# An audio tower on one core: paired-precision matmuls merged into wide ones, the bias through TensorE

## The chip, the cores and the metric

The kernel runs on one core of a Trainium2 chip. The metric is the device time of one execution in microseconds (us), lower is better; a run's value is the median of its executions.

## The reference, cut to what matters

```python
# x: (64, 256, 128)
idx = jnp.arange(n_patches)[:, None] * 8 + jnp.arange(16)[None, :]       # 31 patches of 16 samples
patches = x[:, idx, :].transpose(0, 1, 3, 2).reshape(B, 31, 128 * 16)
y = jnp.einsum('bnk,dk->bnd', patches, W) + b                             # width 192: "embedding"
y = (y - mu) * rsqrt(var + 1e-5) * gamma + beta
...
xn = layernorm(...) ; zxbcdt = xn @ W_in                                  # state space block
xBC = silu(conv4(xBC)); dt = softplus(dt_raw + dt_bias)
h = h * decay[..., None, None] + (dt * x)[..., None] * B ; y = h . C      # scan over 31 steps
g = rmsnorm((y + D * xh) * silu(z)) * rms_w ; h1 = g @ W_out + residuals
...
scores = softmax(mean(x) @ Wg.T); one expert of 3 per sequence
h = gelu(x @ W1[e] + b1[e]); y = h @ W2[e] + b2[e]; out = h1 + score * y  # 192 -> 768 -> 192
```

## The kernel before

Stage one goes over the 64 sequences in 16 tiles of 4 sequences (124 tokens on the partitions); a group `g` is two tiles (`j` = 0, 1), so there are 8 groups. The five engines each run an instruction list written out by hand, a function `body(g)` for g = 0 to 10: it embeds group g, projects and convolves group g-1, mixes group g-2 and finishes group g-3. The first bodies are unrolled, three or four of them are a loop. There is no scheduler: each list is executed in order, and the engines meet only through counting semaphores (`wait_ge`, `need`). `Steps.settle` makes an engine wait for its own last instruction of a chain.

The products are made in float32r from two halves, high and low: high x high + high x low + low x high. For the embedding (`embed`) the weights lie in `WT[:, t, 0:384]`, columns 0 to 191 the high half and 192 to 383 the low half of tap t; `xTh` and `xTl` are the transposed samples. A tile has 16 taps and 3 matmuls of 192 columns for each, all summed in `bE[0:124, 0:192]`, one PSUM bank that both tiles of a group use in turn: the next `embed` waits for `v_emb`, the read of the bank. On VectorE `embedding(q, j, 0)` adds the bias `tokb` (192 values broadcast to 124 partitions by a DMA) and writes `emb`; two more steps take its statistics, GpSimd (`root_a`, `scale`, `root_b`) makes the roots and scales, VectorE (`norm_a`, `norm_b`) normalises to `h0` and `xc`, and TensorE transposes `xc` (`turn_norms`). On TensorE tile 1 of a group is embedded in four pieces between the projections (`project`).

The tile 1 embedding on VectorE stands behind the convolutions and the softplus steps of the group before; ScalarE there does `silu(2)`, `silu(3)`, then the exponent `dec`, which GpSimd needs for `deceye`, which TensorE's `prepare` needs (L1467) as the second product of the next body. GpSimd's `dteye` (L897) follows VectorE's `dt` (L1222).

At the start SyncE issues the weight loads, two x tiles, `W_in` and then 17 loads of constants, which all count on `c_const`. VectorE waits for all 17 before `alogc`, and so before everything of `body(0)`; TensorE waits for none of them.

Stage two takes 18 expert tiles. Per tile: GpSimd gathers rows (`L426`, three tiles ahead), VectorE normalises (`bb`) and prepares `resid`, TensorE transposes (L624), multiplies up (L614, 12 matmuls of 384 columns), ScalarE applies Gelu, TensorE transposes (L654), ScalarE and VectorE split into `hTh` and `hTl`, TensorE multiplies down (L640 to L644, 6 chunks of 3 matmuls of 192 columns, in `eD[p]`), VectorE's `fin` computes `res` = product x weight + `resid` and GpSimd scatters it (`L437`).

## Time and profile before

| | us |
|---|---|
| median of 3 runs | 392.44 (391.38 to 394.78) |
| the profiled execution | 390.18 |
| its span, first to last instruction | 388.0 |
| TensorE busy | 329.8 (85%) |
| VectorE busy | 242.0 (62%) |
| ScalarE busy | 173.3 (45%) |
| GpSimd busy | 197.1 (51%) |

Mean granted TensorE clock: 0.899 of full speed. Busy time of TensorE is a union of instructions that overlap, so the distance between two starts is read, not the length of one row. Stage one lasts until about 250 us, the choice of experts until about 287 us, and stage two until the end.

### The profile page before, as it was taken

Reading aid. Unit: us, or ns where it says so; the run is one execution under the profiler, and the core shown is the slowest. Engines: PE = TensorE matmul, PEld = TensorE weight load, DVE = VectorE, ACT = ScalarE, POOL = GpSimd, SP = SyncE. Lnnn points to the kernel's source line nnn. Section 1 sums busy time; section 2 is a strip of 40 time slices with the busy share of each in tenths; the row PEclk is TensorE's granted clock in tenths of the full one; section 3 lists DMA queues with packets and bytes.
Section 4 is the critical chain, followed back from the end, with each engine's and each line's share of the span. In section 5 each row is a group of like instructions: output and inputs, shape, how many; then the busy total and the mean of one; then the engine's idle time right before and its main releaser. Section 6 shows DMA issues by size and latency. Waiting matters only on the chain.

```text
span 388.0 us, 8936 instructions
## 1 busy us (share of the span) xinstructions
PE 329.8 (85%) x2600; PEld 314.9 (81%) x2601; DVE 242.0 (62%) x724; ACT 173.3 (45%) x373; POOL 197.1 (51%) x353
## 2 busy tenths in 40 slices
PE   2849997999999999999999699572149999999992
PEld 2849897999999989999999599472039999999992
DVE  1705587979979977879799765615225544554531
ACT  1702465675764755847637446000024443344430
POOL 2003537558558476486594711300354676767533
PEclk9987999999999989999999755765559999999998
DMA  7731114041050320410200000000111111111000
GB/s 206 197 108 57 57 35 144 2 122 57 23 175 3 96 101 5 128 63 10 77 3 26 4 13 16 2 18 10 39 32 32 34 40 40 32 28 35 20 19 21
DMA packets 16618, 20.64 MB, mean 53 GB/s; under 512 B 7047, under 2 KB 12821, under 8 KB 16397
## 3 DMA queue, kind: packets, MB, share of 16 engines
q1 hardware_dynamic: 12556, 17.15, 14.8%
q0 software_dynamic: 4032, 3.12, 3.3%
q8 instruction: 16, 0.26, 0.3%
q14 instruction: 14, 0.11, 0.1%
HBM read 16.83 MB, written 3.25 MB: 52 GB/s over the span
## 4 chain that ended last, share of the span: by engine, by line
PE 51%; DVE 15%; POOL 9%; DMA 9%; issue 8%; SPq 5%; ACT 1%; POOLq 1%; DVEq 0%
PE bank L614 10%; DMA hid<-hrow 6%; PE bank L1449 5%; PE bank L1396 4%; PE bank L1400 3%; PE bank L1398 3%; DVE acc L1241 3%; PE bank L640 3%; PE bank L642 3%; PE bank L644 3%; PE bank L654 3%; SPq L714 3%; PE bank L1515 2%; PE bank L1488 2%; PE bank L1381 2%
## 5 line engine op out<-in xcount | busy, mean ns | idle before, releaser
L1396 PE MATMUL bank<-WT,xTh 128*124 128x192 f32 x256 | 71.7, 280 | 0.0
L1398 PE MATMUL bank<-WT,xTh 128*124 128x192 f32 x256 | 70.4, 275 | 0.0
L1400 PE MATMUL bank<-WT,xTl 128*124 128x192 f32 x256 | 70.4, 275 | 0.0
L1396 PEld LDWEIGHTS bank<-WT,xTh 128*124 128x124 f32 x256 | 49.4, 193 | 0.0
L1398 PEld LDWEIGHTS bank<-WT,xTh 128*124 128x124 f32 x256 | 49.3, 193 | 0.0
L1400 PEld LDWEIGHTS bank<-WT,xTl 128*124 128x124 f32 x256 | 49.1, 192 | 0.0
L1241 DVE SCALAR_TENSOR_TENSOR acc<-taps,cw,acc 128x240 f32<-128x240 f32 (+2 forms) x96 | 44.5, 464 | 3.9 <-ACT acc L978 3.9
L1449 PE MATMUL bank<-xnh,WIh 96*128 96x248 f32 x112 | 33.7, 301 | 0.0
L1449 PE MATMUL bank<-xnl,WIh 96*128 96x248 f32 x112 | 33.0, 295 | 0.0
L1449 PE MATMUL bank<-xnh,WIl 96*128 96x248 f32 x112 | 32.9, 294 | 0.0
L426 POOL DMA_INDIRECT rows<-hid,idg x18 | 26.2, 1456 | 11.9 <-issue 11.9
L640 PE MATMUL bank<-W2s,hTh 128*124 x108 | 29.6, 274 | 2.4 <-DVE hTl L578 1.7
L437 POOL DMA_INDIRECT out<-res,ids x18 | 24.6, 1367 | 13.4 <-issue 13.4
L472 ACT ACTIVATE hTh<-bank 128x372 fp32r<-128x372 f32 x36 | 15.3, 478 | 32.4 <-PE bank L654 32.4
L642 PE MATMUL bank<-W2s,hTh 128*124 x108 | 29.4, 272 | 0.0
L644 PE MATMUL bank<-W2s,hTl 128*124 x108 | 29.2, 270 | 0.0
L614 PE MATMUL bank<-W1h,bTh 96*124 x72 | 28.1, 390 | 0.5 <-issue 0.5
L457 ACT ACTIVATE hg<-bank 124x384 f32<-124x384 f32 x36 | 17.7, 492 | 20.3 <-PE bank L614 20.3
L1381 PE MATMUL bank<-ident,xraw 128*128 128x128 f32 x128 | 19.8, 305 | 7.5 <-DVE xTl L1063 7.5
L614 PE MATMUL bank<-W1h,bTl 96*124 x72 | 25.0, 347 | 0.0
L614 PE MATMUL bank<-W1l,bTh 96*124 x72 | 24.9, 346 | 0.0
L1381 PEld LDWEIGHTS bank<-ident,xraw 128*128 128x128 f32 x128 | 16.4, 160 | 9.2 <-DMA xraw<-in_x 6.4
(193 smaller groups left out, 922.7 us busy)
## 6 DMA issues: line engine op xcount, KB each, us to landing
xraw<-in_x SPq DMA_DIRECT2D x16, 512.0 KB, 4.8
w1raw<-in_L_ffn_W SPq DMA_DIRECT2D x6, 288.0 KB
w2raw<-in_L_ffn_W SPq DMA_DIRECT2D x6, 288.0 KB, 4.7
wtraw<-in_L_tok_W SPq DMA_DIRECT2D x2, 768.0 KB, 7.1
hid<-hrow SPq DMA_DIRECT2D x16, 94.0 KB
wiraw<-in_L_attn_W_in SPq DMA_DIRECT2D x1, 676.5 KB, 11.8
CT<-BC SPq DMA_DIRECT2D x8, 62.0 KB, 4.9
woraw<-in_L_attn_W_out SPq DMA_DIRECT2D x1, 288.0 KB
```

Source lines behind the costliest of these rows:

```text
L426: gp.indirect_dma_start(out=rows[:, p, :], out_offset=None, in_=hid, in_offset=bass.IndirectOffsetOnAxis(ap=idg[:, p:p + 1], axis=0), boun ...
L437: gp.indirect_dma_start(out=out_rows, out_offset=bass.IndirectOffsetOnAxis(ap=ids[:, p:p + 1], axis=0), in_=res[:, p, :], in_offset=None, ...
L614: last = te.matmul(eU[f][0:T, 0:FH], a[0:k, par, c * T:(c + 1) * T], b[0:k, w], start=(n == 0), stop=(n == 5))
L640: te.matmul(eD[p][0:T, 0:DM], hTh[:, p, c * T:(c + 1) * T], high, start=(c == 0), stop=False)
L642: te.matmul(eD[p][0:T, 0:DM], hTh[:, p, c * T:(c + 1) * T], rest, start=False, stop=False)
L644: last = te.matmul(eD[p][0:T, 0:DM], hTl[:, p, c * T:(c + 1) * T], high, start=False, stop=(c == FC - 1))
L1241: st.did(ve.scalar_tensor_tensor(a[:, :, back * SB:T], p[:, :, 0:T - back * SB], cw[:, i, TAPS - 1 - back:TAPS - back], a[:, :, back * SB: ...
L1381: last = te.transpose(bT[h][:, r * 128:(r + 1) * 128], xraw[:, j, (4 * h + r) * F:(4 * h + r + 1) * F], ident[:, :])
L1396: te.matmul(bE[0:T, 0:DM], hi[:, t % ST, w], WT[:, t, 0:DM], start=(t == 0), stop=False)
L1398: te.matmul(bE[0:T, 0:DM], hi[:, t % ST, w], WT[:, t, DM:2 * DM], start=False, stop=False)
L1400: last = te.matmul(bE[0:T, 0:DM], lo[:, t % ST, w], WT[:, t, 0:DM], start=False, stop=(t == PL - 1))
L1449: last = te.matmul(bIn[i][:, 0:T2], w[:, c, col:col + 128], a[:, c, :], start=(n == 0), stop=(n == 5))
```

## The change

The two products with the high half of the samples become one matmul of 384 columns (`WT[:, t, :]`); its columns 0 to 191 collect high x high, columns 192 to 383 high x low and, by a second matmul of 192 columns, low x high. Per tap two matmuls stand for three; the expert's down projection is changed alike. So a sum lies in two halves of a bank. For the embedding ScalarE copies the half of the columns 192 to 383 to `emb` (`embedding_low`), and VectorE adds the other half to it. For the down projection VectorE runs two chained operations. The bias is no longer added by VectorE: a matmul of a row of ones (`ones_row`) with `bias_row` (its high and low half side by side) opens each tile's sum. `tokb` is loaded as one row; ScalarE and VectorE make `bias_row` from it behind their wait for `c_const`, and the first `embed` waits for it (`v_bias`).

```diff
-        tokb = sb("tokb", [T, DM])
+        tokb = sb("tokb", [1, DM])
+        bias_row = sb("bias_row", [1, 2 * DM], F32R)
+        ones_row = sb("ones_row", [1, T], F32R)
...
-                    pool.wait_ge(v_fin, i + 1)
+                    pool.wait_ge(v_fin, 2 * i + 2)
...
+                st = Steps(dve, v_fin, 2, i)
+                for half, base in ((0, resid[:, ds(i, 1), :]), (1, res[:, p:p + 1, :])):
+                    if half:
+                        st.settle()
+                    st.did(ve.scalar_tensor_tensor(
+                        res[:, p:p + 1, :],
+                        eD[p][0:T, half * DM:(half + 1) * DM].rearrange("p (a d) -> p a d", a=1),
+                        wt[:, ds(i, 1)], base, ALU.mult, ALU.add))
...
+                    def rest(c):
+                        te.matmul(eD[p][0:T, DM:2 * DM], hTl[:, p, c * T:(c + 1) * T],
+                                  W2s[:, ds(e_down * FC + c, 1), 0:DM].rearrange("p a d -> p (a d)"),
+                                  start=False, stop=False, skip_group_check=True)
                     for c in range(FC):
-                        te.matmul(eD[p][0:T, 0:DM], hTh[:, p, c * T:(c + 1) * T], high,
-                                  start=(c == 0), stop=False)
-                        te.matmul(eD[p][0:T, 0:DM], hTh[:, p, c * T:(c + 1) * T], rest,
-                                  start=False, stop=False)
-                        last = te.matmul(eD[p][0:T, 0:DM], hTl[:, p, c * T:(c + 1) * T], high,
-                                         start=False, stop=(c == FC - 1))
+                        if c > 0:
+                            rest(c)
+                        last = te.matmul(eD[p][0:T, 0:2 * DM], hTh[:, p, c * T:(c + 1) * T],
+                                         W2s[:, ds(e_down * FC + c, 1), :].rearrange("p a d -> p (a d)"),
+                                         start=(c == 0), stop=(c == FC - 1), skip_group_check=True)
+                        if c == 0:
+                            rest(c)
...
+            sp.dma_start(tokb[:, :], tok_b.partition_broadcast(1)).then_inc(c_const, 16)
...
+            def embedding_low(q, j):
+                act.wait_ge(t_emb, 2 * q + j + 1)
+                need(act, v_ln[j], VLN * (q - 1) + VLN_H0)
+                ac.activation(emb[:, j, :], bE[0:T, DM:2 * DM], ACT.Copy).then_inc(a_emb, 1)
...
             act.wait_ge(c_const, 16 * CONSTS)
+            ac.activation(bias_row[:, 0:DM], tokb[:, :], ACT.Copy).then_inc(a_bias, 1)
...
+            ve.tensor_copy(ones_row[:, :], ones[0:1, 0:T]).then_inc(v_bias, 1)
...
-                    dve.wait_ge(t_emb, 2 * q + j + 1)
+                    dve.wait_ge(a_emb, 2 * q + j + 1)
                     need(dve, p_ln[j], LNP * (q - 1) + LNP_RS0)
-                    st.did(ve.tensor_tensor(emb[:, j, :], bE[0:T, 0:DM], tokb[:, :], ALU.add))
+                    st.did(ve.tensor_tensor(emb[:, j, :], bE[0:T, 0:DM], emb[:, j, :], ALU.add))
...
             dve.wait_ge(c_const, 16 * CONSTS)
+            dve.wait_ge(a_bias, 1)
+            ve.tensor_tensor(bias_row[:, DM:2 * DM], tokb[:, :], bias_row[:, 0:DM].bitcast(F32), ALU.subtract)\
+              .then_inc(v_bias, 1)
...
                 if isinstance(k, int) and k == 0:
                     pe.wait_ge(v_wt, PL // 2)
+                    pe.wait_ge(v_bias, 2)
...
+                if taps[0] == 0:
+                    te.matmul(bE[0:T, 0:2 * DM], ones_row[:, :], bias_row[:, :], start=True, stop=False,
+                              skip_group_check=True)
                 for t in range(*taps):
-                    te.matmul(bE[0:T, 0:DM], hi[:, t % ST, w], WT[:, t, 0:DM],
-                              start=(t == 0), stop=False)
-                    te.matmul(bE[0:T, 0:DM], hi[:, t % ST, w], WT[:, t, DM:2 * DM],
-                              start=False, stop=False)
-                    last = te.matmul(bE[0:T, 0:DM], lo[:, t % ST, w], WT[:, t, 0:DM],
-                                     start=False, stop=(t == PL - 1))
+                    te.matmul(bE[0:T, DM:2 * DM], lo[:, t % ST, w], WT[:, t, 0:DM],
+                              start=False, stop=False, skip_group_check=True)
+                    last = te.matmul(bE[0:T, 0:2 * DM], hi[:, t % ST, w], WT[:, t, :],
+                                     start=False, stop=(t == PL - 1), skip_group_check=True)
```

On VectorE at the start, between the wait for the constants and the first embedding, this stood before (names: `alogc`, `WO` and `rate` are small constants, `xTl` the low half of the samples; in brackets the semaphores waited for):

```order
L1349 TENSOR_SCALAR alogc<-alog 124x6 [waits c_const]
L1351 TENSOR_SCALAR WO<-woraw,rmsw 128x192 x3
L1354 TENSOR_SCALAR rate<-expa 124x6 [waits a_expa]
L1063 TENSOR_TENSOR xTl<-bank,xTh 128x512 [waits v_wo,v_wi,a_xh,a_wi,t_wt]
L1063 TENSOR_TENSOR xTl<-bank,xTh 128x512 [waits a_xh]
L1083 TENSOR_TENSOR emb<-bank,tokb 124x192 [waits t_emb]
```

And now:

```order
L1375 TENSOR_TENSOR bias_row<-tokb,bias_row 1x192 [waits a_bias,c_const]
L1377 TENSOR_SCALAR alogc<-alog 124x6
L1379 TENSOR_SCALAR WO<-woraw,rmsw 128x192 x3
L1382 TENSOR_SCALAR rate<-expa 124x6 [waits a_expa]
L1088 TENSOR_TENSOR xTl<-bank,xTh 128x512 [waits v_wo,v_wi,a_xh,a_wi,t_wt]
L1088 TENSOR_TENSOR xTl<-bank,xTh 128x512 [waits a_xh]
L1108 TENSOR_TENSOR emb<-bank,emb 124x192 [waits a_emb]
```

The low half of the bias row is made first behind the constants, and the embedding waits for ScalarE (`a_emb`) in place of TensorE (`t_emb`).

On TensorE the first embedding begins like this before (`ident` with `xraw` is the transposition of samples):

```order
L1381 MATMUL bank<-ident,xraw 128x128 [waits v_xl]
L1381 MATMUL bank<-ident,xraw 128x128 x3
L1396 MATMUL bank<-WT,xTh 124x192 [waits v_xl,v_wt]
L1398 MATMUL bank<-WT,xTh 124x192
```

And now:

```order
L1409 MATMUL bank<-ident,xraw 128x128 [waits v_xl]
L1409 MATMUL bank<-ident,xraw 128x128 x3
L1423 MATMUL bank<-bias_row,ones_row 124x384 [waits v_xl,v_bias,v_wt]
L1428 MATMUL bank<-WT,xTl 124x192
L1430 MATMUL bank<-WT,xTh 124x384
```

The first product now also waits for the bias row (`v_bias`).

On ScalarE the end of a body, from the last two Silus to the exponent `dec`, before:

```order
L995 ACTIVATE zs<-bank 128x248 [waits t_in] x2
L989 ACTIVATE xs<-acc 128x248 [waits v_cv] x2
L1016 ACT_TABLE_LOAD
L1016 ACTIVATE dec<-dtA 124x12 [waits v_sp]
L930 ACTIVATE skip<-h,rs 124x192 [waits p_ln0]
```

And now:

```order
L1015 ACTIVATE zs<-bank 128x248 [waits t_in] x2
L1009 ACTIVATE xs<-acc 128x248 [waits v_cv] x2
L949 ACTIVATE emb<-bank 124x192 [waits v_ln1,t_emb]
L1039 ACT_TABLE_LOAD
L1039 ACTIVATE dec<-dtA 124x12 [waits v_sp]
L942 ACTIVATE skip<-h,rs 124x192 [waits p_ln0]
```

The copy of the low half stands behind both Silus and ahead of the table load for the exponent.

## Rows read from the trace of the kernel before

**Rows 1.** Busy time in one stretch: window, PE, PEld, DVE, ACT, POOL, granted clock, DMA

```profile
150.00:180.00 30.00, 30.00 (x274) 29.08 (x274) 26.00 (x82) 19.01 (x43) 18.44 (x32) 1.00 0.21 64
```

**Rows 2.** Timeline of TensorE at the start: start, length, engine, line, operation, idle before

```profile
17.32 0.51 PE L1396 MATMUL bank<-WT,xTh 128*124 128x192 f32 x1
...
30.07 1.94 PE L1381 MATMUL bank<-ident,xraw 128*128 128x128 f32 x8 [6.27 <-DVE xTl L1063]
31.66 0.51 PE L1396 MATMUL bank<-WT,xTh 128*124 128x192 f32 x1
```

**Rows 3.** The chain that ended last, in the first 62 us: start, length, what

```profile
4.71 4.75 SPq L714
...
21.33 6.71 DMA WgT<-in_L_ffn_Wg
...
32.17 0.21 PE bank L1398
...
37.85 0.37 DVE emb L1083
...
44.10 0.61 PE bank L1413 x4
```

**Rows 4.** Busy time in one stretch at the start, columns as in rows 1

```profile
32.00:34.00 2.00, 2.00 (x16) 2.00 (x15) 1.65 (x3) 0.60 (x1) 0.75 (x2) 0.70 0.32 98
```

**Rows 5.** Timeline of TensorE in stage two, up and down projection, full clock

```profile
309.06 0.33 PE L614 MATMUL bank<-W1l,bTh 96*124 x1
...
309.93 0.38 PE L624 MATMUL bank<-ident,bb 124*96 124x124 f32 x2
...
311.40 0.27 PE L644 MATMUL bank<-W2s,hTl 128*124 x1
...
312.91 0.28 PE L642 MATMUL bank<-W2s,hTh 128*124 x1
```

**Rows 6.** Timeline of VectorE: the first embedding, and both of one later body

```profile
30.43 0.35 DVE L1083 TENSOR_TENSOR emb<-bank,tokb 124x192 f32<-124x192 f32 x1
...
173.00 0.36 DVE L1083 TENSOR_TENSOR emb<-bank,tokb 124x192 f32<-124x192 f32 x1 [0.43 <-PE bank L1400]
...
188.47 0.35 DVE L1083 TENSOR_TENSOR emb<-bank,tokb 124x192 f32<-124x192 f32 x1
188.73 0.73 DVE L1226 TENSOR_TENSOR dtA<-dt,rate 124x12 f32<-124x12 f32 x1
```

**Rows 7.** Timeline of ScalarE, end of the same body

```profile
188.29 0.41 ACT L989 ACTIVATE xs<-acc 128x248 f32<-128x248 f32 x1 [1.03 <-DVE acc L1241]
188.72 1.28 ACT L1016 ACT_TABLE_LOAD   x1
```

**Rows 8.** Timeline of GpSimd in the same body

```profile
172.62 1.82 POOL L849 TENSOR_TENSOR W1l<-w1raw,W1h 97x768 f32 x1
...
188.63 0.81 POOL L897 TENSOR_TENSOR dteye<-eye,dt 124x372 f32<-124x372 f32 x1 [2.75 <-DVE dt L1222]
...
190.88 0.80 POOL L905 TENSOR_TENSOR deceye<-eye,dec 124x372 f32<-124x372 f32 x1
```

**Rows 9.** Waits of VectorE from 60 to 215 us: us in total, times, longest

```profile
DVE emb L1083 <- PE bank L1400: 2.3, 3, 1.6
```

**Rows 10.** Timeline of GpSimd in stage two: gathers

```profile
302.85 1.43 POOL L426 DMA_INDIRECT rows<-hid,idg  x1 [0.69 <-issue]
...
308.00 1.43 POOL L426 DMA_INDIRECT rows<-hid,idg  x1 [0.69 <-issue]
...
359.59 1.56 POOL L426 DMA_INDIRECT rows<-hid,idg  x1 [0.69 <-issue]
```

**Rows 11.** Timeline of VectorE in stage two: the last tile's rows, the last result

```profile
363.20 0.57 DVE L564 TENSOR_SCALAR bb<-rows 124x192 f32<-124x192 f32 x1 [0.97 <-DMA rows<-hid,idg]
...
382.24 0.42 DVE L548 SCALAR_TENSOR_TENSOR res<-bank,wt,resid 124x192 f32<-124x192 f32 x1 [2.40 <-PE bank L644]
```

**Rows 12.** Timeline of TensorE: the last tile's transposition

```profile
365.71 0.38 PE L624 MATMUL bank<-ident,bb 124*96 124x124 f32 x2
```

More of the change, by code:

```diff
@@ L286, in audio_tower @@
         a_expa = sem("a_expa")
+        a_bias = sem("a_bias")
+        a_emb = sem("a_emb")
+        v_bias = sem("v_bias")
         t_wt = sem("t_wt")
@@ L547, in fin @@
                 need(dve, c_s[p], 16 * turns(i, p))
-                ve.scalar_tensor_tensor(res[:, p:p + 1, :],
-                                        eD[p][0:T, 0:DM].rearrange("p (a d) -> p a d", a=1),
-                                        wt[:, ds(i, 1)], resid[:, ds(i, 1), :], ALU.mult, ALU.add)\
-                  .then_inc(v_fin, 1)
+                st = Steps(dve, v_fin, 2, i)
[6 more added lines that the diff above has]
+                        wt[:, ds(i, 1)], base, ALU.mult, ALU.add))
             def at(s, par):
@@ L634, in at @@
                     pe.wait_ge(v_hl, 2 * i + 2)
-                    need(pe, v_fin, i - 1)
-                    for c in range(FC):
-                        row = W2s[:, ds(e_down * FC + c, 1), :]
-                        high = row[:, :, 0:DM].rearrange("p a d -> p (a d)")
-                        rest = row[:, :, DM:2 * DM].rearrange("p a d -> p (a d)")
-                        te.matmul(eD[p][0:T, 0:DM], hTh[:, p, c * T:(c + 1) * T], high,
-                                  start=(c == 0), stop=False)
-                        te.matmul(eD[p][0:T, 0:DM], hTh[:, p, c * T:(c + 1) * T], rest,
-                                  start=False, stop=False)
-                        last = te.matmul(eD[p][0:T, 0:DM], hTl[:, p, c * T:(c + 1) * T], high,
-                                         start=False, stop=(c == FC - 1))
+                    need(pe, v_fin, 2 * (i - 1))
+                    def rest(c):
+                        te.matmul(eD[p][0:T, DM:2 * DM], hTl[:, p, c * T:(c + 1) * T],
+                                  W2s[:, ds(e_down * FC + c, 1), 0:DM].rearrange("p a d -> p (a d)"),
+                                  start=False, stop=False, skip_group_check=True)
+                    for c in range(FC):
+                        if c > 0:
[5 more added lines that the diff above has]
+                            rest(c)
                     last.then_inc(t_dn, 1)
@@ L711, in _ @@
             sp.dma_start(wiraw[:, :, :], W_in.rearrange("(c p) k -> p c k", p=DH)).then_inc(c_wi, 16)
-            for dst, src in ((tokb, tok_b), (gamma, tok_gamma), (beta, tok_beta), (dtb, dt_bias),
-                             (alog, A_log)):
+            sp.dma_start(tokb[:, :], tok_b.partition_broadcast(1)).then_inc(c_const, 16)
+            for dst, src in ((gamma, tok_gamma), (beta, tok_beta), (dtb, dt_bias), (alog, A_log)):
                 sp.dma_start(dst[:, :], src.partition_broadcast(T)).then_inc(c_const, 16)
@@ L947, in body @@
                       .then_inc(a_w1, 1)
+                if live(g):
+                    embedding_low(g, 0)
                 if live(g - 1):
@@ L1013, in body @@
                     silu(3)
+                if live(g):
+                    embedding_low(g, 1)
+                if live(g - 1):
                     act.wait_ge(v_sp, SP * q + SP)
```

## The prediction

> **What bounds the kernel now.** The first view to read is the busy time by stretches. In the middle of stage one TensorE is busy without a gap, VectorE 26.00 of 30 us, GpSimd 18.44 [rows 1]. That looks like a kernel bound by TensorE, and the change takes work from TensorE. But a full TensorE says only that it is never late by much, not that the others have room. So the second view is who waits for whom. VectorE, which runs in order through everything else, waited for the embedding on TensorE only 3 times between 60 and 215 us, 2.3 us in total, 1.6 of it in one body [rows 9]; its other waits are round trips to GpSimd, which TensorE does not touch. VectorE is therefore nearly as much the bound as TensorE: if TensorE were infinitely fast, stage one would win about those 2.3 us, plus a little where ScalarE waits for projections.
>
> The third view is the chain at the start. The first embedding starts at 17.32 us, long before the constants are there [rows 2]; the last constant (`WgT`) lands at 21.33 + 6.71 = 28.04, and only then VectorE goes on [rows 3]. Afterwards TensorE stood idle for 6.27 us until VectorE had split the second tile [rows 2]. So the first embedding, some 6 us of work, is free today.
>
> In stage two TensorE is full as well, and beside it GpSimd issues a gather every 308.00 - 302.85 = 5.15 us [rows 10], waiting for nothing but its own issue.
>
> **TensorE's part.** The starts are counted, not the lengths. Narrow (192 columns): from 311.40 to 312.91 are 14 matmuls, 0.108 us each. Wide (384 columns): from 309.06 to 309.93 five, 0.174 us each [rows 5]. A tap costs 3 x 0.108 = 0.324 us now, and 0.174 + 0.108 = 0.282 after, 0.042 less. Bounds: the load of a narrow one's weights can hide beneath the wide one, 0.16 + 0.107 = 0.267 at best; at worst 0.30. A tile: 16 x 0.282 + 0.174 for the bias row = 4.69 us against 16 x 0.324 = 5.18; over 16 tiles TensorE is relieved of 7.9 us. In stage two 6 x 0.042 = 0.25 us per tile, 4.5 us over 18. Taken for gain as they stand, these would be 12.4 us, 3%. The next three parts say what reaches the end.
>
> By the Trainium skill (TensorE: Matmul & The Clock Gate, section Back-to-back issue gap) pairs of load and matmul sustain about 81 ns at 128 columns and 131 ns at 512. An estimate between them gives 0.089 and 0.114 us, a tap of 0.20 for 0.27, and the sum below would end about 1 us lower. The rows 5 of this case (0.108 and 0.174) speak against that.
>
> **The start: 4.0 us slower.** Now the first product waits for the bias row, and that for all constants: 28.04, then ScalarE's copy of one row and VectorE's subtraction. No row shows these; the nearest, 0.35 for 192 columns on VectorE [rows 6], is their upper end with hand-over, 0.2 the lower. TensorE starts at about 28.95 instead of 17.32. It has been idle for 11 us, and I take its clock to be at half, as it was after the idle stretch before 30.07: there a narrow matmul took 0.21, twice 0.108 [rows 3], and the mean granted clock was still 0.70 from 32 to 34 [rows 4]. What that cost there: half of the 1.59 us of transposition (30.07 to 31.66 [rows 2]) and 6.0 - 5.2 in the embedding behind it, 1.6 together. With the same loss the first embedding takes 4.69 + 1.6 = 6.3 and ends at 35.2. Then the hand-over 0.2, ScalarE's copy about 0.35 (0.41 is the row for 248 columns [rows 7]) and 0.1, so VectorE adds at 35.85 where it did at 30.43 [rows 6], 5.4 us later. The second embedding starts at 36.3 instead of 31.66 and takes 4.7 instead of 6.0, since TensorE hardly rests before it: done at 41.0 instead of 37.7, and at VectorE, with the copy, 3.7 us later than the 37.85 of rows 3. VectorE's own chain from tile 0 to tile 1 gives the upper end, 5.4, of which 0.5 comes back where it waited for x. I take 4.5 for the arrival at `turn_norms` (44.10 [rows 3]); from there a chain of handovers runs without slack into the bodies, so it stays. Against it stands the load of `tokb`, one row instead of 124: SyncE stood 4.75 us in a later issue of the same kind [rows 3], so the constants may come earlier, between 0 and 1.5 us; I take 0.5. Sum: +4.0, ends +2.2 and +5.4.
>
> **The bodies of stage one: 1.4 us faster.** Of the 7.9 us only VectorE's waits come back, up to 2.3 [rows 9]; the one of 1.6 shrinks by some 0.6, since TensorE was slow there for its clock and stays so; the others vanish, and about 0.5 where ScalarE waits. ScalarE's copy of 0.35 is new on the way to VectorE, but for tile 0 TensorE is 0.5 earlier, which covers it. For tile 1 the copy stands behind the last Silu (188.29, 0.41 long): it starts at about 188.6, VectorE adds at 189.0 instead of 188.47 [rows 6, 7], 0.5 later in seven bodies, 3.7 us if it passed on. What hides it: the next operation, `dtA`, took 0.73 us for 12 elements, from 188.73 to 189.46, until GpSimd's `dteye` (188.63 + 0.81 = 189.44) was done [rows 6, 8]. An addition out of PSUM is not held up by GpSimd: the one at 173.00 took 0.36 beside a GpSimd operation of 1.82 [rows 6, 8]. So the addition falls into time in which `dtA` stood anyhow, and ends about 189.35, ahead of 189.46. I let 0.05 per body through, 0.3 in all. `dec` moves 0.35 behind, its table load ended at 190.0 [rows 7]; `deceye` starts at 190.88, so it is still in time. The bias row on TensorE lies beneath VectorE. Sum: -1.7 + 0.3 = -1.4, ends -3 and +3.7.
>
> **Stage two: 1.5 us faster.** The last gather is issued at 359.59, its rows are normalised by 363.20 + 0.57 = 363.77, and TensorE takes them at 365.71 [rows 10 to 12]: 1.9 us of slack. TensorE would save 14 x 0.25 = 3.5 us until there, but GpSimd does not come faster, and its first scatter waits for `fin`, now two operations of 0.42 [rows 11] and a hand-over, 0.45 us later. So 1.4 us are won until there, or 0.9 if the longer `fin` holds up scatters by a little. Behind it three down projections save 0.25 each and the last result costs 0.48 more, on the path: -0.3. Together -1.5, ends -2.5 and +0.5.
>
> **Sum.** +4.0 - 1.4 - 1.5 = +1.1 us. The profiled execution, 390.2 (2.2 around the span of 388.0), would become 391.3; it lies 2.3 below the median 392.44, and against that I forecast **393.5**.
>
> **Rivals.** *The copy is not hidden* (16%): the addition itself, or `dtA` behind it, is held until GpSimd is done. For it: VectorE is nearly the bound, and each 0.5 in its list passes on. Against it: rows 6 and 8 at 173.00. Seven bodies at 0.5: 3.5 us more, 397. It decides from 0.45 per body. *The clock falls* (10%): TensorE now idles about 1 us per body before L1467, and a dip costs: in the body where the embedding waited 1.6 us, TensorE lost about that [rows 9]. If each of five bodies had one, +8, 401. The idle stretch of 6.27 at the start did bring the low clock [rows 2, 3]; 1 us is far from that. *TensorE does bound* (14%): VectorE's list has more air than its waits show, and 7.9 + 4.5 less the start's 4.0 arrive in good part, -5 to -8: 386. For it: TensorE 30.00 of 30 [rows 1]. Against it: rows 9. *The start costs nothing* (5%): the constants land much earlier, as SyncE's queue is freed: 389.5. The forecast itself keeps 55%.
>
> **Numbers.** About 1%, 3.9 us, is what a measurement of this kernel tells from no change. The forecast's own range is 390.5 to 396.5. The range reaches from 388.5, into the faster rivals, to 398.5, above the copy rival; beyond are the clock rival and most of the TensorE one, about 2 in 10. Faster by over 1% (below 388.5): 0.13; slower (above 396.4): the copy and the clock rival and a tail of the forecast, 0.27; the rest 0.60.
>
> **What the profile would show.** The first embedding matmul at 28.7 to 29.2 and `turn_norms` (44.10 before) at 47 to 49. Wide and narrow starts 0.17 and 0.11 apart. The distance between tile 1 additions on VectorE within 0.3 us of before, `dtA` behind it short (under 0.3). TensorE waiting for `deceye` about 1 us per body. In stage two the last gather at its old distance from the first, and GpSimd without waits between. The forecast would be wrong if the embedding's weights of the first tile did not wait, or if VectorE's additions were followed by a long `dtA` all the same.

## The result and the profile after

| | before | after |
|---|---|---|
| median, us | 391.91 (389.03 to 394.78, 4 runs) | 400.47 (397.35 to 402.55, 4 runs) |
| the profiled execution | 390.18 | 399.71 |
| its span | 388.0 | 398.0 |
| mean granted TensorE clock | 0.899 | 0.870 |

The ratio is 1.0235, with an interval of 1.0182 to 1.0289: 9 us slower, outside the forecast range of 388.5 to 398.5. Some executions of a kernel take over 1% longer than its fastest; the ratios leave them out, and two traces below are of such executions: that of two products for a tap, and that of the 52 matmuls at the start.

**Where the time went.** One event that every body has dates the difference: TensorE's product with `deceye` (L1467 before, L1497 after), the second product of each body from `body(2)` on. Its starts, numbered from the first such product, beside four other events:

| | turn_norms, tile 0 | 1st `deceye` | 2nd | 7th | first gather | last scatter |
|---|---|---|---|---|---|---|
| before | 44.10 | 61.29 | 86.49 | 216.94 | 279.68 | 383.98 |
| after | 47.55 | 65.76 | 93.83 | 223.39 | 288.64 | 394.00 |
| difference | +3.45 | +4.47 | +7.34 | +6.45 | +8.96 | +10.02 |

So there are four losses: 3.45 at the start; 3.9 more until the 2nd `deceye`; 2.5 in the last bodies and the choice of experts; 1.1 in stage two. The middle bodies lose nothing, and 0.9 even comes back there. The views of each follow.

TensorE's timeline at the start, as [rows 2] of before (start, length, engine, line, operation, idle before):

```profile
27.62 0.65 PE L1423 MATMUL bank<-bias_row,ones_row 1*124 1x384 f32 x1 [10.70 <-issue]
...
28.89 0.36 PE L1428 MATMUL bank<-WT,xTl 128*124 128x192 f32 x1
...
29.41 0.36 PE L1428 MATMUL bank<-WT,xTl 128*124 128x192 f32 x1
...
31.97 0.25 PE L1428 MATMUL bank<-WT,xTl 128*124 128x192 f32 x1
...
32.25 0.25 PE L1428 MATMUL bank<-WT,xTl 128*124 128x192 f32 x1
```

The first product comes at 27.62 for 17.32, behind 10.7 us of idle time. The row names no releaser; ScalarE's row shows what it waited for, the bias row, made behind the last constant (`WgT`), and VectorE's half of it ends at 27.52:

```profile
26.71 0.36 ACT L1052 ACTIVATE bias_row<-tokb 1x192 fp32r<-1x192 f32 x1 [8.53 <-DMA WgT<-in_L_ffn_Wg]
```

A tap takes 0.52 us at first and 0.28 later: half clock, then full clock. That is the forecast 0.282.

The chain that ended last, as [rows 3] (start, length, what):

```profile
34.77 0.34 ACT emb L949
35.14 0.37 DVE emb L1108
...
41.41 0.28 DVE emb L1108
...
47.55 0.61 PE bank L1443 x4
...
52.83 2.56 PE bank L1479 x12
55.55 0.36 PE bank L1430
56.47 1.39 PE bank L1479 x12
```

The first addition of VectorE comes at 35.14 (30.43 before), and `turn_norms` at 47.55. Behind it stands what the forecast didn't have: twelve projection matmuls take 2.56 us, and the same twelve 1.39 a little later. The granted clock shows why. Busy time by stretches, as [rows 1] (window, TensorE, its weight loads, VectorE, ScalarE, GpSimd, granted clock, DMA), first of the kernel before:

```profile
52.00:56.00 4.00, 4.00 (x38) 4.00 (x38) 3.44 (x16) 3.94 (x9) 2.36 (x6) 1.00 0.00 0
66.00:72.00 6.00, 6.00 (x68) 5.66 (x67) 5.55 (x10) 3.14 (x6) 5.84 (x8) 1.00 0.00 0
227.00:243.00 16.00, 16.00 (x79) 15.98 (x79) 8.65 (x32) 9.33 (x21) 1.63 (x2) 0.55 0.06 17
243.00:255.00 12.00, 7.49 (x49) 6.48 (x49) 7.57 (x20) 1.69 (x3) 3.83 (x4) 0.72 0.02 6
```

and the same stretches after, with the middle of stage one:

```profile
52.00:56.00 4.00, 4.00 (x21) 4.00 (x20) 1.68 (x6) 1.40 (x4) 1.18 (x2) 0.57 0.01 2
66.00:72.00 6.00, 6.00 (x21) 4.69 (x21) 4.83 (x9) 2.28 (x4) 4.54 (x8) 0.50 0.29 104
150.00:180.00 30.00, 29.43 (x243) 27.66 (x243) 25.86 (x80) 17.81 (x39) 21.06 (x34) 1.00 0.21 63
227.00:243.00 16.00, 14.27 (x77) 13.60 (x78) 12.10 (x42) 8.35 (x19) 4.34 (x7) 0.50 0.05 14
243.00:255.00 12.00, 11.84 (x47) 10.52 (x45) 3.47 (x10) 3.73 (x9) 2.31 (x3) 0.50 0.02 6
```

In this execution of the kernel before, the clock was full in the first two stretches; after, it is at or near half (0.50 is 1.2 of 2.4 GHz). What stands ahead of the second one, in TensorE's timeline after:

```profile
65.76 1.34 PE L1497 MATMUL bank<-deceye,same 124*124 124x372 f32 x2 [1.78 <-POOL deceye L917]
68.32 0.68 PE L1423 MATMUL bank<-bias_row,ones_row 1*124 1x384 f32 x1
```

A wait of 1.78 us, then half the clock, and the embedding from 68.32 takes some 7.0 us where it takes 5.0 in later bodies. In the last bodies the low clock was there before the change, and now lasts longer.

The middle of stage one. Here is the place at which the forecast hid ScalarE's copy, all engines in one timeline, as [rows 6 to 8]:

```profile
168.60 0.41 ACT L1009 ACTIVATE xs<-acc 128x248 f32<-128x248 f32 x1 [1.03 <-DVE acc L1266]
...
168.92 0.31 ACT L949 ACTIVATE emb<-bank 124x192 f32<-124x192 f32 x1
168.93 0.81 POOL L909 TENSOR_TENSOR dteye<-eye,dt 124x372 f32<-124x372 f32 x1 [2.74 <-DVE dt L1247]
169.25 1.28 ACT L1039 ACT_TABLE_LOAD   x1
169.26 0.36 DVE L1108 TENSOR_TENSOR emb<-bank,emb 124x192 f32<-124x192 f32 x1 [0.41 <-ACT emb L949]
169.54 0.23 DVE L1251 TENSOR_TENSOR dtA<-dt,rate 124x12 f32<-124x12 f32 x1
```

VectorE waits 0.41 for the copy, adds in 0.36 beside GpSimd's `dteye`, and `dtA` shrinks from 0.73 [rows 6] to 0.23. The copy is hidden, as forecast. The addition takes only one input from SBUF and isn't slowed: it took 0.35 [rows 6] and 0.37 at the start too. `dtA` takes two, and both times it ended 0.02 to 0.03 us behind `dteye`, whenever it had begun. The Trainium skill (SBUF — State Buffer, section Who interferes with whom) has it so: a VectorE instruction with two inputs in SBUF contends with a GpSimd instruction that reads SBUF, one with a single SBUF input doesn't; these rows agree.

Who waits for whom from 60 to 215 us, as [rows 9] (us in total, times, longest), one row for VectorE and one for TensorE:

```profile
DVE emb L1108 <- ACT emb L949: 6.8, 12, 2.8
```

```profile
PE bank L1497 <- POOL deceye L917: 3.8, 5, 1.8
```

From the 2nd to the 7th `deceye` the bodies take 129.56 us after and 130.45 before. The body of before in which VectorE waited 1.6 us for TensorE (4th to 5th `deceye`, 27.47 us, 26.17 after) makes the difference; each of the others is within 0.3 us of its counterpart. So the middle bodies are neither faster nor slower for the change.

Stage two, GpSimd's timeline, as [rows 10]:

```profile
328.53 1.42 POOL L431 DMA_INDIRECT rows<-hid,idg  x1 [0.68 <-issue]
329.96 0.19 POOL L438 COPY ids<-idx 124x1 uint32 x1
330.33 0.18 POOL L699 TENSOR_TENSOR idle<-idle 1x1 f32<-1x1 f32 x1 [0.17 <-POOL ids L438]
331.23 1.37 POOL L442 DMA_INDIRECT out<-res,ids  x1 [0.72 <-issue]
...
333.76 1.45 POOL L431 DMA_INDIRECT rows<-hid,idg  x1 [0.69 <-issue]
```

against the same two small operations before:

```profile
319.70 0.19 POOL L433 COPY ids<-idx 124x1 uint32 x1
319.98 0.19 POOL L687 TENSOR_TENSOR idle<-idle 1x1 f32<-1x1 f32 x1
```

The gathers lie 5.23 us apart, 5.13 before. The difference stands between the copy of the indices and the small operation that GpSimd places between its wait and its scatter: 0.37 for 0.28. Over the eleven distances behind the seventh gather that makes 0.8 us. Another 0.9 lies in one distance, from the sixth gather to the seventh (7.69 for 6.79); it is between 6.9 and 10.1 in the runs below and isn't assigned. The five distances ahead of it have the remaining 0.2. From the last gather to the last scatter the kernel is 0.9 faster (24.39 to 23.49): there VectorE waits for TensorE, and the shorter down projection arrives. The runs below agree, with 24.1 to 24.9 for the narrow down projection and 23.2 to 23.7 for the wide one. The sum is +1.06.

How the last tile's rows are taken up (VectorE, then TensorE), as [rows 11, 12]:

```profile
373.90 0.64 DVE L573 TENSOR_SCALAR bb<-rows 124x192 f32<-124x192 f32 x1 [1.00 <-DMA rows<-hid,idg]
...
376.23 0.38 PE L633 MATMUL bank<-ident,bb 124*96 124x124 f32 x2
```

The rows are ready at 374.54, and TensorE takes them 1.7 us later, where it was 1.9 before.

### The profile page after: what moved, and what is told of

It is laid out like the page before. It is cut to its first block, busy times and chain, and to the rows that moved or that the text cites. A ratio compares the mean times of both kernels' runs of the same rounds, so it can differ in the third digit from the quotient of the medians.

```text
span 398.0 us, 8191 instructions
## 1 busy us (share of the span) xinstructions
PE 331.0 (83%) x2252; PEld 306.7 (77%) x2253; DVE 243.7 (61%) x744; ACT 177.7 (45%) x390; POOL 196.7 (49%) x353
## 4 chain that ended last, share of the span: by engine, by line
PE 26%; POOL 21%; issue 19%; DVE 15%; DMA 12%; POOLq 2%; ACT 2%; DVEq 1%; SPq 0%; ACTq 0%
DMA hid<-hrow 6%; PE bank L1430 5%; PE bank L1479 5%; DMA rows<-hid,idg 4%; POOL rows L431 3%; PE bank L1428 3%; DVE acc L1266 2%; POOL out L442 2%; DMA wtraw<-in_L_tok_W 2%; PE bank L653 2%; POOL rs L843 2%; POOL mix L879 2%; PE bank L1545 2%; POOL h L828 1%; POOL h L827 1%
## 5 line engine op out<-in xcount | busy, mean ns | idle before, releaser
L1430 PE MATMUL bank<-WT,xTh 128*124 128x384 f32 x256 | 78.8, 369 | 0.0
L1428 PE MATMUL bank<-WT,xTl 128*124 128x192 f32 x256 | 68.1, 266 | 0.0
L1430 PEld LDWEIGHTS bank<-WT,xTh 128*124 128x124 f32 x256 | 49.4, 193 | 0.0
L653 PE MATMUL bank<-W2s,hTh 128*124 x108 | 34.0, 364 | 4.7 <-DVE hTl L587 4.6
L573 DVE TENSOR_SCALAR bb<-rows 124x192 f32<-124x192 f32 x18 | 7.6, 423 | 33.2 <-DMA rows<-hid,idg 33.2
L653 PEld LDWEIGHTS bank<-W2s,hTh 128*124 128x124 f32 x108 | 20.0, 185 | 8.2 <-issue 8.1
L646 PE MATMUL bank<-W2s,hTl 128*124 x108 | 24.6, 255 | 0.0
L818 POOL TENSOR_TENSOR rs<-mv,eps 124x1 f32<-124x1 f32 x16 | 3.0, 190 | 42.0 <-DVE mv L1113 42.0
L1479 PEld LDWEIGHTS bank<-xnl,WIh 96*128 96x128 f32 x112 | 23.7, 212 | 0.0
L1479 PEld LDWEIGHTS bank<-xnh,WIh 96*128 96x128 f32 x112 | 23.7, 212 | 0.0
```

Of the source, the lines that this page charges most:

```text
L646: te.matmul(eD[p][0:T, DM:2 * DM], hTl[:, p, c * T:(c + 1) * T], W2s[:, ds(e_down * FC + c, 1), 0:DM].rearrange("p a d -> p (a d)"), start ...
L653: last = te.matmul(eD[p][0:T, 0:2 * DM], hTh[:, p, c * T:(c + 1) * T], W2s[:, ds(e_down * FC + c, 1), :].rearrange("p a d -> p (a d)"), st ...
L1428: te.matmul(bE[0:T, DM:2 * DM], lo[:, t % ST, w], WT[:, t, 0:DM], start=False, stop=False, skip_group_check=True)
L1430: last = te.matmul(bE[0:T, 0:2 * DM], hi[:, t % ST, w], WT[:, t, :], start=False, stop=(t == PL - 1), skip_group_check=True)
L1479: last = te.matmul(bIn[i][:, 0:T2], w[:, c, col:col + 128], a[:, c, :], start=(n == 0), stop=(n == 5))
```

## Experiments

Each run is compared with the kernel before on the same chip, and the ratio is given with its interval.

**The bias product last.** In the changed kernel the bias product closes the sum instead of opening it.

```diff
-                if taps[0] == 0:
-                    te.matmul(bE[0:T, 0:2 * DM], ones_row[:, :], bias_row[:, :], start=True, ...)
...
                 if taps[1] == PL:
+                    if isinstance(k, int) and k == 0:
+                        pe.wait_ge(v_bias, 2)
+                    last = te.matmul(bE[0:T, 0:2 * DM], ones_row[:, :], bias_row[:, :], start=False, ...)
```

> The changed kernel with one edit: the bias product closes each tile's sum instead of opening it, so only that product waits for the bias row, and the first tile's 32 other products run before the constants land. Theory A (the start costs what the profile after shows, and the rest follows from it): the first embedding matmul starts near 17.3 us, the first turn_norms is back from 47.55 to about 44.3, and the time falls by 3.3 us or more against the changed kernel's 400.5, to 394 to 397; ratio to before 1.005 to 1.013. Theory B (the loss between 50 and 76 us is from a lower TensorE clock because TensorE now has less to do, not from the late start): turn_norms comes back, but the stretches of half clock between 50 and 76 us stay, and the ratio stays at 1.015 or above.

Measured: 393.14, ratio 1.0019 (0.9984 to 1.0055). TensorE's timeline:

```profile
16.59 0.42 PE L1427 MATMUL bank<-WT,xTh 128*124 128x384 f32 x1
...
27.44 0.68 PE L1435 MATMUL bank<-bias_row,ones_row 1*124 1x384 f32 x1 [6.08 <-DVE bias_row L1375]
...
44.18 0.60 PE L1447 MATMUL bank<-ident,xc 124*96 124x124 f32 x4 [0.64 <-DVE xc L1142]
```

The embedding is done early again, only one product waits for the bias row, and `turn_norms` is back at 44.18. The time is better than either theory expected. Everything else of the change is in this kernel, and together it costs nothing that can be told from zero: about 8 of the 9 us come from the first product's wait, with what follows from it.

**The halves of the change.** The first run has the changed embedding with the old down projection and last sum, the second the reverse.

> The changed embedding (wide matmuls, bias row, ScalarE's copy) with the down projection and fin of the kernel before. By the profiles stage one and the choice of experts carry +9.0 us of the +10.0 and stage two +1.1. Theory A: 399 to 400, ratio 1.018 to 1.022, the distance from first gather to the end as in the kernel before (108.3 us). Rival (stage two carries more, hidden in the profiled execution): 396 or less.

> The embedding of the kernel before with the changed down projection and the two operations of fin. Theory A (GpSimd's stream of gathers and scatters bounds stage two and is held up by the longer fin): +0.5 to +1.5 us, ratio 1.001 to 1.004, gathers 5.23 us apart, first gather near 280. Rival of the prediction on record (TensorE's saving arrives up to the slack of the last gather): -1.5 us, ratio 0.996, gathers 5.14 to 5.15 apart.

Measured: embedding alone 399.27, ratio 1.0193 (1.0131 to 1.0255); down projection alone 391.93, ratio 1.0022 (0.9986 to 1.0058). The loss is in the embedding; the first gather is at 288.40 there and at 278.49 with the down projection alone.

**The wait alone.** The kernel before gets one line: TensorE waits for the constants ahead of its first embedding. The embedding is not wide.

```diff
                     pe.wait_ge(v_wt, PL // 2)
+                    pe.wait_ge(c_const, 16 * CONSTS)
```

> The kernel before with one wait added: TensorE waits for all constants ahead of the first embedding, nothing else of the change. Theory A (the late start is the cause of the loss in stage one, with what it does to the clock behind it): turn_norms at 48 to 50 us instead of 44.1, ratio 1.015 to 1.022, 398 to 400. Rival (the wide matmuls, the copy or the lighter TensorE are needed for the loss): only the direct delay, ratio up to 1.013, and no half-clock stretch that the kernel before lacks.

Measured: 396.47, ratio 1.0117 (1.0064 to 1.0169). Its stretches:

```profile
52.00:56.00 4.00, 4.00 (x27) 4.00 (x26) 2.38 (x7) 1.75 (x6) 1.18 (x2) 0.66 0.01 2
66.00:72.00 6.00, 5.71 (x49) 5.44 (x50) 4.56 (x9) 2.18 (x4) 4.35 (x8) 1.00 0.40 142
```

The ratio is below the 1.015 to 1.022 of theory A, inside the rival's bound of 1.013; but the rival's other sign failed, as the first dip of the clock does come with the wait alone. The second, at 66 us, is not there. It stands in three kernels that have the wait and the wide embedding (the changed one, its embedding alone, and the one below with 52 matmuls at the start). From the 1st to the 2nd `deceye` they take 28.06 or 28.07 us, where this one takes 25.20. That is nearly 3 us which the wait alone does not bring. The ratios, 1.0117 here and 1.0193 with the changed embedding, point the same way, but their intervals overlap. Why the dip needs both was not tested. Part of it may not need the wait at all. The kernel before also took 25.20 us there when it was profiled. But with the bias product last it was 26.5, and in two runs below that keep the old embedding (the last operation twice, and the one that counts by two) 26.7 and 26.8. All of these had a short dip of the clock, to 0.57 to 0.83 from 60 to 64 us. So up to half of the 2.9 us that the change lost between these two products may be something that executions without the wait have too.

From the 2nd to the 7th `deceye` this kernel takes 129.56 us, to the hundredth what the changed one takes. So the wide embedding gives the middle bodies nothing.

**TensorE relieved.** This is the kernel before with two narrow products for a tap instead of three. High x low and low x high are both left out, and one product of low x low stands in their place, so the sum is less exact than that of the kernel before.

> The kernel before with two narrow products per embedding tap instead of three (high x high and one of low x low; the output is not the reference's). TensorE is relieved of 256 x 0.108 = 27.6 us, three and a half times what the change takes from it. Theory A (VectorE and its round trips bound stage one): the bodies stay 25.2 to 26.1 us apart and the time moves by -3 to +3 us. Rival (TensorE bounds, as its busy time says): bodies 3 us shorter, -15 us or more.

Measured: 393.06, ratio 1.0031 (0.9972 to 1.009), though TensorE has 27.6 us less work (16 taps x 16 tiles x 0.108). In its trace the clock is low in a place where it was full before, and full in the middle bodies, where TensorE now has 3 us of 30 free:

```profile
42.00:58.00 16.00, 15.33 (x77) 14.79 (x76) 10.95 (x40) 9.33 (x21) 5.16 (x11) 0.55 0.01 2
100.00:130.00 30.00, 26.84 (x234) 25.17 (x233) 26.92 (x82) 19.34 (x44) 19.52 (x31) 1.00 0.22 66
```

One might say that the relief was real and the lower clock ate it. The middle bodies speak against that, since their clock is full: from the 2nd to the 6th `deceye` this kernel takes 104.37 us, the changed one 104.38 and the one with the wait alone 104.39. So TensorE is not what bounds these bodies, although it is busy 30.00 of 30 us [rows 1]. Work taken from it turned into waiting there, and into lower clock elsewhere: the mean granted clock of this kernel's six executions was 0.849 to 0.878, that of the kernel before on the same chip 0.882 to 0.903.

**Filling TensorE's waits early on.** First the changed kernel with 18 unused wide matmuls at three places: 4 ahead of the first `turn_norms`, 4 ahead of the first step sizes, and 10 where TensorE waits for the first `deceye`. Then, instead of them, 52 during TensorE's wait for the bias row.

```diff
+            def filler(n, b=bank[7]):
+                for _ in range(n):
+                    te.matmul(b[:, 0:2 * DM], WT[:, 0, 0:128], WT[:, 1, :], start=True, stop=True)
...
+                if isinstance(g, int) and g == 1:
+                    filler(4)
...
+                if isinstance(u, int) and u == 0:
+                    pe.wait_ge(a_z, NC)
+                    filler(10)
```

> The changed kernel with idle TensorE time filled at three places only: 4 wide matmuls into a spare bank ahead of the first turn_norms, 4 ahead of the first step sizes, 10 where it waits for deceye of the first mixing. They add work of 3.1 us to TensorE and take no wait away. Theory A (the half clock at 50 to 54 and 64 to 71 us follows idle TensorE): both stretches vanish and the time falls by 2 to 4 us against 400.5, ratio 1.013 to 1.018. Rival (the clock falls for another reason or the bodies hide it): same stretches, ratio 1.022 or more.

> The changed kernel with 52 wide matmuls into a spare bank while TensorE waits for the bias row (about 9 us of the 10.7). Theory A: the first embedding then runs at full clock, 5.0 instead of 6.9 us, turn_norms comes 1.5 to 2 us earlier than 47.55, and the time falls by 1.5 to 2 us, ratio 1.018 to 1.020. If the stretches of half clock at 50 to 71 us depend on where the start lies, they may vanish too: then up to -5 us, ratio 1.010.

Measured: the first 397.18, ratio 1.0124 (1.0064 to 1.0185); the second 400.84, ratio 1.0202 (1.0145 to 1.0259). The stretches of the first:

```profile
52.00:56.00 4.00, 4.00 (x34) 4.00 (x33) 2.42 (x10) 1.64 (x5) 1.19 (x2) 1.00 0.02 6
66.00:72.00 6.00, 6.00 (x44) 5.62 (x42) 5.29 (x10) 2.32 (x5) 4.54 (x9) 1.00 0.09 36
```

With 18 matmuls in its waits TensorE keeps the full clock, and the 2nd `deceye` comes at 90.50 instead of 93.83. These matmuls only add work, and the last ten a wait; so the dips are a cause of the loss, 3.3 us of it, and don't only stand beside it. (Another dip came up in this run, at about 141 to 150 us, and the first gather at 285.94 is 2.7 us earlier than in the changed kernel.) Filling the start alone does not help by the ratio. `turn_norms` was expected 1.5 to 2 us earlier and came at 47.76, not earlier at all. In its trace the mean granted clock was 1.00 from 17 to 27 us, and yet 0.77 from 28 to 32 and 0.66 from 48 to 56.

**The last bodies filled.** The kernel before with unused matmuls at four waits of the last three bodies and 36 ahead of the first expert tile, then the changed kernel with these and the 18 of above.

```diff
             pe.wait_ge(v_r, VR_ALL)
+            for _ in range(36):
+                te.matmul(bank[2][:, 0:2 * DM], W2s[:, 0, 0:128], W2s[:, 1, :], start=True, stop=True)
...
+                if isinstance(g, int) and g == NG:
+                    pe.wait_ge(v_emb, EMB * (2 * NG - 1) + EMB_READ)
+                    filler(14, bE)
...
+                if isinstance(g, int) and g == NG + 1:
+                    filler(18, bE)
```

> The kernel before with idle TensorE time filled at the end of stage one and in the choice of experts: 14, 18, 6 and 30 wide matmuls into the free embedding bank at four waits of the last three bodies, 36 ahead of the first expert tile. Theory A (TensorE's half clock from 215 us to 290 us comes with idle time and lies on the path, as 42 projection matmuls took 9.2 us there at 0.22 each for 0.116): the stretch from 227 to 243 shortens by about 5 us and the first expert products by 2, and the time falls by 5 to 8 us, ratio 0.98 to 0.987. Rival (the fillers lie on the path themselves or the clock stays low): ratio 1.00 or above.

> The changed kernel, whole, with filler matmuls at the second tile, as in the run that filled the middle, and at the end of stage one, as in e9. Theory A (the half clock in the last bodies is the rest of the loss, beside the late start and the last sum): ratio 0.993 to 1.00, and what remains against the filled kernel before is the late start, 3.5 us, and the last sum, 1 us. Rival (the last bodies' clock is not on the path): 1.012, as with the middle alone.

Measured: the filled kernel before 387.77, ratio 0.988 (0.9822 to 0.9937); the filled changed kernel 390.66, ratio 0.9973 (0.9919 to 1.0027). The stretches of the latter:

```profile
52.00:56.00 4.00, 4.00 (x35) 4.00 (x34) 2.38 (x12) 2.54 (x8) 1.41 (x3) 1.00 0.03 6
66.00:72.00 6.00, 6.00 (x51) 5.67 (x52) 5.92 (x11) 2.70 (x7) 4.86 (x8) 1.00 0.02 6
227.00:243.00 16.00, 13.67 (x97) 12.97 (x95) 11.11 (x39) 9.44 (x23) 2.33 (x4) 0.89 0.07 18
243.00:255.00 12.00, 11.36 (x89) 10.53 (x88) 6.69 (x19) 1.57 (x3) 3.84 (x4) 1.00 0.04 10
```

Idle time of TensorE in the last bodies and the choice of experts cost the kernel before 1.2%, somewhat less than expected (1.3 to 2). With fillers in both, the change costs 0.9973 - 0.988 = 0.9%, 3.6 us, where it costs 2.35% without. What is missing, more than half, went with the low clock, or at least with the fillers. With intervals of 0.6% on either side the size is known to 3 us only. The 3.6 us look like the 3.45 of the start, but the two profiled executions don't show them so: they are 3.2 us apart at `turn_norms` (46.91 and 43.73), only 0.6 at the first gather (277.64 and 277.03), and 2.2 at the last scatter, of which 1.7 is the unassigned distance before the seventh gather. Where the rest of the cost lies stays open.

**Wide embedding without the wait, and with the filled end.** The first run has the bias product last and the old down projection; the second has the fillers of the last bodies as well.

> The changed kernel's wide embedding with the bias product last instead of first, and the down projection and last sum as before the change. Theory A (a wide embedding is worth nothing, as VectorE bounds the bodies, and costs nothing once the bias row is not waited for): ratio 0.997 to 1.003. Rival (the shorter embedding is worth its 0.26 us a body and more): ratio 0.995 or below.

> The kernel of e10 with the filler matmuls of e9. If the two edits are independent and the wide embedding is worth nothing, its ratio is that of e9 (by Theory A there 0.98 to 0.987). It is the fastest of all if the wide embedding gives 0.5 us or more.

Measured: 392.25, ratio 1.0028 (0.998 to 1.0075), and 386.12, ratio 0.9886 (0.9837 to 0.9935), that of the filled kernel before (0.988). Within half a per cent the two edits are independent, and the wide embedding is worth nothing.

**What lengthens stage two.** First the last operation twice on the narrow down projection (the second takes a maximum over the same half, so the output isn't the reference's):

> The kernel before, narrow matmuls throughout, where fin runs a second, chained operation over the same half of the bank (a maximum, so the output is no longer the reference's). It separates the second VectorE operation from the wide matmuls. If the second operation is what holds GpSimd up: gathers 5.23 apart, +1.5 to +2.5 us, ratio 1.004 to 1.007 (TensorE gives nothing back here). If the pitch comes from the wide matmuls instead: 5.15 apart and at most +0.5 us at the very end.

Measured: 395.32, ratio 1.0072 (1.0029 to 1.0115), the gathers 5.23 apart. So the 5.23 doesn't come from the wide matmuls. (The ratio is at the upper end of what was expected, above that of the changed down projection, which has the same distance; the difference isn't explained.) But the edit changed two things, the operation and the number that GpSimd waits for. Two runs part them. First the kernel before with one operation that counts by two:

```diff
-                    pool.wait_ge(v_fin, i + 1)
+                    pool.wait_ge(v_fin, 2 * i + 2)
...
-                  .then_inc(v_fin, 1)
+                  .then_inc(v_fin, 2)
```

> The kernel before, with its single last operation of a tile counting by two instead of one, so that GpSimd waits for 2i+2 where it waited for i+1; nothing else. Theory A (the gathers lie 5.23 us apart instead of 5.14 because GpSimd's stream has to work out a second value for its wait, and the stream is bound by its own issue): gathers 5.23 apart, the copy of the indices to the small operation behind it 0.37 instead of 0.28, stage two 1 to 1.5 us longer, ratio 1.002 to 1.004. Rival (the second VectorE operation itself delays the scatter): gathers 5.14 apart, ratio 1.000.

Then the changed down projection on the embedding of before, with both operations, the first counted on a semaphore of its own:

```diff
+        v_fin0 = sem("v_fin0")
...
+                    if half:
+                        dve.wait_ge(v_fin0, i + 1)
+                    ve.scalar_tensor_tensor(...).then_inc(v_fin if half else v_fin0, 1)
```

> The changed down projection alone, on the embedding of before, with the two last operations kept, but the first counted on a semaphore of its own, so that GpSimd waits for i+1 as before the change. Theory A (the count is what costs): gathers 5.14 apart, stage two 1.0 to 1.6 us shorter than with the changed down projection alone, ratio 0.997 to 1.000. Rival (the second operation costs): gathers 5.23 apart, ratio 1.002 as with the changed down projection alone.

Measured: 393.10, ratio 1.0023 (0.9981 to 1.0065), and 393.51, ratio 0.9998 (0.9957 to 1.0038); the times alone tell nothing apart. GpSimd's timelines do. One operation that counts by two:

```profile
336.82 0.19 POOL L433 COPY ids<-idx 124x1 uint32 x1
337.18 0.18 POOL L687 TENSOR_TENSOR idle<-idle 1x1 f32<-1x1 f32 x1 [0.17 <-POOL ids L433]
```

Two operations with the old number:

```profile
334.89 0.19 POOL L434 COPY ids<-idx 124x1 uint32 x1
335.17 0.19 POOL L694 TENSOR_TENSOR idle<-idle 1x1 f32<-1x1 f32 x1
```

0.36 and gathers 5.23 apart in the first, 0.28 and gathers mostly 5.12 to 5.18 apart in the second. In stage two's pace the second operation on VectorE is hidden; the number that GpSimd waits for is not. Beside it GpSimd also waits for `i + 1` copies (`p_is`), so before the change one value served both waits, and `2 * i + 2` has to be worked out for each tile. That this is done by an extra instruction of GpSimd's sequencer is my reading of the 0.09 us; the trace has no row for such an instruction.

**All edits together.** The whole change, with the bias product last, the first of the two last operations counted apart, and the last bodies filled.

> The whole change with three edits: the bias product last, the filler matmuls of the last bodies, and the first of the two last operations counted apart. If the three are independent it stands with the filled kernel with the old down projection, ratio 0.985 to 0.99, as the wide down projection itself is worth nothing while GpSimd's issue sets the pace. Rival (the down projection is worth 0.25 us a tile once GpSimd's count is mended): 4 us less, ratio 0.98 or below.

Measured: 387.20, ratio 0.9807 (0.9744 to 0.987), better than expected (0.985 to 0.99) by the ratio, though not by the time: the filled kernels stand at 387.77, 386.12 and 387.20. These three are the fastest of all, 1.1% to 1.9% below the kernel before, and nothing here orders them. The ratio's interval does not exclude the rival, 4 us less from the wide down projection. The trace does: the gathers lie mostly 5.11 to 5.21 us apart, as with the narrow one, and only the end is shorter, 23.67 us from the last gather to the last scatter for 24.47 in the filled kernel with the narrow one.

## Why the prediction was wrong

**What bounds the kernel: right, and it was the main point.** The reading that a full TensorE [rows 1] is not the bound of the middle bodies held: 27.6 us taken from it gave nothing, and left these bodies as long as they were. That VectorE and its round trips are the bound is read from its waits [rows 9], and no run here makes VectorE faster.

**TensorE's part: right.** 0.28 per tap against 0.282. The 0.20 that the prediction set beside it, as an estimate, is not seen.

**The start: right.** Forecast: +4.0 in the sum, +4.5 at `turn_norms` before what the constants give back. Measured: +3.45 at `turn_norms`. ScalarE's copy began at 26.71, behind constants that were expected at 28.04, so these came 1.3 us earlier, inside the 0 to 1.5 that were allowed; copy, subtraction and handover took the 0.91 us that were expected (first product at 27.62 for 28.95). The half clock in the first embedding was foreseen; from the first product to ScalarE's copy of the sum are 7.1 us where 6.5 were expected.

**The step that failed: "from there a chain of handovers runs without slack into the bodies, so it stays".** It didn't stay at 4; it grew to 7.3 us by the 2nd `deceye` and to 9.0 by the first gather. The term that the sum lacks is what the clock costs in the bodies behind the start. The delay leaves TensorE with waits, behind these the clock is at half, and at half clock 12 projection matmuls took 2.56 us for 1.39 and an embedding 7.0 for 5.0. Filling the waits brought the full clock back, and 3.3 us with it. The forecast saw the effect once, at the start, and took it as paid there. The rows that would have warned were [rows 2, 4]: the low clock behind a wait, in a kernel that was about to get a wait of 11 us ahead of its first bodies. And the last bodies of the kernel before run near half clock already (0.55 from 227 to 243 us); the prediction never asked what a shift does there.

**The clock rival** gave 401 at 10%, and the median was 400.5. Its mechanism, waiting that lowers the clock, was the right one; its place wasn't. It put a dip into each of five middle bodies, where TensorE was to wait about 1 us for `deceye`. It waits about 0.5 there, and there is no dip: the clock is 1.00 from 150 to 180. The dips are around the first two `deceye` and at the end. So the 10% were too few, and its 401 was right by luck.

**The bodies: the copy right, the gain wrong.** The copy is hidden as described. The 1.7 us from VectorE's waits did not arrive through the wide matmuls. VectorE now waits for the embedding 6.8 us from 60 to 215 us, more than the 2.3 [rows 9], as ScalarE's copy stands between. The bodies are no longer for it, so I read these waits as falling into air that VectorE's list has elsewhere. The 0.9 us between the 2nd and the 7th `deceye` is the absence of the one long wait, and it is absent with the old embedding too: the wait alone and the down projection alone take the same 129.56 us there. The term was 1.4 and is 0.

**Stage two: wrong by 2.6.** Forecast -1.5, measured +1.1. The forecast kept the last gather at its old distance from the first, but for 0.45 us by which the second operation was to hold up the first scatter. That distance grew by 2.0. The second operation is hidden; what was not priced is the value of the wait beside it, 0.09 us a tile on the one stream that has no air, 0.8 of the 2.0. Behind the last gather the forecast let TensorE use up the 1.9 us in which the rows lay ready. It didn't: the slack is still 1.7, and from the last gather to TensorE's transposition the kernel won 0.4 us (6.12 to 5.72). So this slack was not just TensorE's work that wanted to be shorter. Behind the transposition it won 0.5, where the forecast had 0.3.

Without the clock's part the measured pieces are 3.45 + 0 + 1.1 = 4.6 us, against the forecast +1.1. So even with the clock foreseen, the forecast would have been 3.5 us short, by what the middle and stage two were to give back and didn't.

## What to carry to other kernels

A wait given to TensorE is priced twice: what it moves, and what the clock does in the stretches behind it; look where TensorE already waits a little and ask what another microsecond there makes of it. A sum that needs a late value can take it last instead of first, and that one exchange took back nearly all of this loss. And where an engine is bound by its own issue, look at the values it waits for as well as at its operations: one wait on another value cost 0.09 us a tile here.

## What the runs showed of the hardware that was not expected

- Unused matmuls at the right waits of TensorE made a kernel faster: 0.988 for the kernel before, with 104 of them.
- Taking work from a TensorE that isn't the bound lowered its clock: with 27.6 us less work the mean granted clock was 0.849 to 0.878 for 0.882 to 0.903, and in the profiled execution 0.55 from 42 to 58 us, where it was full before.
- Filling the long wait ahead of the first embedding didn't keep the clock up in the bodies behind it (0.66 from 48 to 56 us, in one execution); filling the short waits within the bodies did (1.00 from 52 to 56 us).
- A wait on `2 * i + 2` instead of `i + 1`, the value of the wait next to it, cost GpSimd 0.09 us for each tile: 5.23 instead of 5.13 between two gathers.
